# Graph attention: source logit stored twice in each row, a larger-of-two in place of the leaky step and the subtraction, and 68 instead of 72 units kept during the build

## The chip, the core and the metric

The kernel runs on one core of a Trainium2 chip. The metric is the device time of one execution in microseconds (us), the median of the runs. A core has TensorE (PE in the rows; PEld is its weight load), VectorE (DVE), ScalarE (ACT), GpSimd (POOL) and SyncE (SP, which only issues transfers here); each works through its own list of instructions in order, and they meet at semaphores.

## The reference, cut to what matters

A stack of four graph layers over 6,250 nodes with 96 channels and 200,000 edges that are sorted by target; each layer is followed by a residual sum and a layer norm. Only the first layer, an attention with 4 heads of 24 channels, is touched:

```python
h = (x @ W).reshape(n, HEADS, C_HEAD)
a_src = jnp.einsum('nhc,hc->nh', h, att_src)
a_dst = jnp.einsum('nhc,hc->nh', h, att_dst)
e = a_src[src] + a_dst[dst]
e = jnp.where(e > 0, e, NEG_SLOPE * e)          # NEG_SLOPE = 0.2
m = jax.ops.segment_max(e, dst, num_segments=n)
ex = jnp.exp(e - m[dst])
s = jax.ops.segment_sum(ex, dst, num_segments=n)
alpha = ex / (s[dst] + 1e-16)
msg = h[src] * alpha[:, :, None]
out = jax.ops.segment_sum(msg, dst, num_segments=n)
```

The kernel sums the unscaled messages and the exponentials in one pass and divides at the end. In place of the maximum `m` it subtracts a bound per target (`hv`), and it cuts each shifted logit off at 60.

## The kernel before

**Rows.** Nodes stand in 49 blocks of 128. A first projection (`project(0, ...)`, PE lines L656 and L667) gives each node a row of T0 = 100 numbers, its 96 channels and its 4 source logits, which goes to a table in HBM (L433). The 4 target logits and the 4 bounds per node stay on the chip (`there`), split in three bf16 parts.

**Steps.** Edges are taken in 1,616 tiles of 128; a slot is a group of four tiles, and a body is four slots (q = 0 to 3), so the first attention pass has 101 bodies and 404 slots. A unit is eight tiles, half a body.

**Kept rows.** GpSimd gathers the source rows of the first pass from the table by index, one indirect transfer per tile (L628), into one of two buffers of a unit each; SyncE stores each finished unit to a second array in HBM, `fetch` (`keep_unit`, L447), and GpSimd refills that buffer only when the store has landed. There are 202 units. They start right after the projection and go on beside the sort of the edges (34 units) and the gather of its keys (4), beside the build of the edge lists for later layers (72), and the remaining 92 beside the first pass. SyncE's order is fixed: it stores the 72 units of the build's share in a loop, then waits until the build's lists are stored and VectorE has raised `listed`, then issues the row loads of body 0 (`load_rows`, L482), and then alternates one `keep_unit` with the loads of one body (`load_body`, which waits for the messages of the body before).

**The build.** VectorE compares (L1518), PE multiplies (L780, L787), ScalarE copies out (L969) and stores (L961); 68 rounds of four chunks.

**A slot of the first pass** (`body0`). VectorE sums the three parts of target logit and bound, which PE spread to the edges (L1579, `dvals`); makes one-hot rows for a later slot (L1104); adds the source logit of the loaded row (L1584); takes the larger of it and 0.2 times it (L1588, the leaky step); subtracts the bound (L1592); cuts off at 60 (L1597). ScalarE takes the exponential (L956), and VectorE multiplies rows by it (L1559, `messages`). PE sums the messages of the four tiles (L714), and two slots later VectorE adds these sums to the accumulator, one tile after the other since two tiles may have the same target block (`add`, L1125: each waits for the one before through `add_link`). The four adds of the older slot stand in between the logit steps of the present one, in an order written out by hand. At the start of a slot VectorE loads four block offsets into registers (`turn_over`, L378).

Of the kernel before, what the change touches and what calls it, by code (L numbers as in the profile page):

```python
# [27 lines left out]
PARTS0 = 3 * 2 * H0  # L28
T0 = D + H0
NO_NODE = 60000  # L30
# [42 lines left out]
KEPT_SORT, KEPT_KEYS = 34, 4  # L73
KEPT_BUILD = LBODIES + 4
KEYS_AFTER = KEPT_SORT + KEPT_KEYS
# [49 lines left out]
def gnn_stack(nc, ins, out):  # L125
    with ExitStack() as ctx:
# [28 lines left out]
        tab96 = tab[:, 0:NB * D].rearrange("p (w c) -> p w c", w=NB)  # L155
        tab100 = tab[:, 0:NB * T0].rearrange("p (w c) -> p w c", w=NB)
        tab192 = tab[:, :].rearrange("p (w c) -> p w c", w=NB)
# [24 lines left out]
        eps = sb("eps", [P, 1])  # L182
        w0 = sb("w0", [D, D + 2 * H0])
        w1 = sb("w1", [D + 1, D])
# [18 lines left out]
        msg = sb("msg", [P, GROUPS, GROUP, PITCH])  # L203
        dvals = sb("dvals", [P, 2, GROUP, 2 * H0])
        logit = sb("logit", [P, 2, GROUP, H2])
# [191 lines left out]
        def _(sp):  # L397
# [36 lines left out]

            store_table(0, tab100)

# [206 lines left out]
        def _(pe):  # L643
# [25 lines left out]

            project(0, w0, D + 2 * H0)  # L670

# [410 lines left out]
        def _(dve):  # L1082
# [142 lines left out]
            for at_, att in ((D, "L0_gnn_att_src"), (T0, "L0_gnn_att_dst")):  # L1225
                chain(v.tensor_tensor(eattr[0:D, 0, :], w0[:, 0:D], vrow[att][0:D, :], ALU.mult))
                chain(v.tensor_reduce(w0[:, at_:at_ + H0], eattr[0:D, 0, :].rearrange("p (h c) -> p h c", h=H0), AX, ALU.add))
            ready("project0")
            there_flat = there[:, :, :].rearrange("p w c -> p (w c)")
# [5 lines left out]
            project(0, take0)  # L1235
            a_src, a_dst, guard = tab100[:, :, D:T0], there[:, :, 0:H0], there[:, :, H0:]
            chain(v.tensor_reduce(gmax[:, 0, :], a_src.rearrange("p w h -> p h w"), AX, ALU.max))
# [41 lines left out]

            htab = tab100[:, :, 0:D]  # L1280
            by_head = tmp[:, :, :].rearrange("p w (h c) -> p w h c", h=H0)
            hv = heads[:, 0, 0:NB * H0].rearrange("p (w h) -> p w h", w=NB)
            ex_self = accv[:, :, D:D + H0]
            with dve.If(load_far(mybir.EngineType.DVE) > 0):
# [3 lines left out]
                with dve.Fori(0, STEPS, 1) as s:  # L1288
# [8 lines left out]
                    dve.wait_ge(mx_gathered, (s + 1) * 16)  # L1297
                    v.tensor_copy(mx_wide_sb, bc(gath[:, 0, D:T0], P)).then_inc(mx_wide, 1)
                    dve.wait_ge(mx_across, s + 1)
# [20 lines left out]
            chain(v.tensor_tensor(ex_self, self_logit, hv, ALU.subtract))  # L1320
            chain(v.tensor_copy(guard, hv))
            ready("self")
# [228 lines left out]
            for j in range(BANKS_A, 8):  # L1551
                dve.sem_inc(bank_full[j], BUILT)
                dve.sem_inc(bank_free[j], BUILT - 1)
            chain(v.memset(msg[:, :, :, D + H0:D + H0 + 1], 1.0))
            ready("listed")

# [6 lines left out]
            def body0(i, first):  # L1563

                g = (i + 1) * 16 if first else dve.snap((i + 1) * 16)
                now = i * BODY if first else dve.snap(i * BODY)
                prev = None if first else dve.snap(i - 1)
                for q in range(GROUPS):
                    p = (q + 2) % GROUPS
                    pi, ps_, pn = (i, now, now + BODY) if q >= 2 else (prev, now - BODY if not first else None, now)  # L1570
                    old = q >= 2 or not first
                    width = D + H0 + 1
                    if old:
                        w = turn_over(p, pi, ps_ + p * GROUP)
                    dve.wait_ge(fetched[q], g)
                    dve.wait_ge(spread[q], i + 1)
                    parts = ps[:, 1 + q % 2, 0:GROUP * PARTS0].rearrange("p (j k c) -> p j c k", j=GROUP, k=3)
                    dst = dvals[:, q % 2, :, :]
                    v.tensor_reduce(dst, parts, AX, ALU.add).then_inc(link[q][0], 1)  # L1579
                    if old:  # L1580
                        make_onehots(p, pn + p * GROUP)
                    dve.wait_ge(link[q][0], i + 1)
                    lg = logit[:, q % 2, :, 0:H0]
                    v.tensor_tensor(lg, gath0[:, q * GROUP:(q + 1) * GROUP, D:D + H0], dst[:, :, 0:H0], ALU.add).then_inc(link[q][1], 1)  # L1584
                    if old:
                        add(p, 0, pi, w, width)
                    dve.wait_ge(link[q][1], i + 1)
                    v.scalar_tensor_tensor(out=lg, in0=lg, scalar=SLOPE, in1=lg, op0=ALU.mult, op1=ALU.max).then_inc(link[q][2], 1)  # L1588
                    if old:
                        add(p, 1, pi, w, width)  # L1590
                    dve.wait_ge(link[q][2], i + 1)
                    v.tensor_tensor(lg, lg, dst[:, :, H0:2 * H0], ALU.subtract).then_inc(link[q][3], 1)  # L1592
                    if old:
                        add(p, 2, pi, w, width)

                    dve.wait_ge(link[q][3], i + 1)
                    v.tensor_scalar(lg, lg, WINDOW, None, ALU.min).then_inc(logits[q], 1)  # L1597

                    if old:
                        add(p, 3, pi, w, width)  # L1600
                    messages(q, i, H0, C0, 0, gath0)
# [247 lines left out]
```

## Time and profile before

| what | value |
|---|---|
| runs | 6468.43, 6468.08, 6460.73 us; median 6468.08 us |
| the profiled execution's own time | 6465.39 us |
| its span from first to last instruction | 6463.6 us |
| busy over the span | PE 5063.9 us, DVE 4585.0 us, POOL 3259.0 us, ACT 2330.6 us |
| granted TensorE clock, mean | 0.824 |

Busy shares over the whole span mix stages with different limits: the sort (to about 600 us), the build (627 to 1316 us), the first attention pass (1353 to 2466 us), then a streamed layer, the second attention pass and two more streamed layers. Only what lies ahead of 2466 us is touched. So the stage is read by itself, and in it the wait that ends last.

### The profile page before, as it was taken

Reading aid. Unit: us, or ns where it says so; the run is one execution under the profiler, and the core shown is the slowest. Engines: PE = TensorE matmul, PEld = TensorE weight load, DVE = VectorE, ACT = ScalarE, POOL = GpSimd, SP = SyncE. Lnnn points to the kernel's source line nnn. Section 1 sums busy time; section 2 is a strip of 40 time slices with the busy share of each in tenths; the row PEclk is TensorE's granted clock in tenths of the full one; section 3 lists DMA queues with packets and bytes.
Section 4 is the critical chain, followed back from the end, with each engine's and each line's share of the span. In section 5 each row is a group of like instructions: output and inputs, shape, how many; then the busy total and the mean of one; then the engine's idle time right before and its main releaser. Section 6 shows DMA issues by size and latency. Waiting matters only on the chain.

```text
span 6463.6 us, 158718 instructions
## 1 busy us (share of the span) xinstructions
PE 5063.9 (78%) x44050; PEld 4359.9 (67%) x44051; DVE 4585.0 (71%) x13303; ACT 2330.6 (36%) x4186; POOL 3259.0 (50%) x3314
## 2 busy tenths in 40 slices
PE   2112888869999993999788888888888859998997
PEld 2111777758888882777677777777777747776775
DVE  6885999968888888665666666666666666655665
ACT  1001888845555563000444444444444430001000
POOL 5778777776667730000277777777777720000000
PEclk7555999955555555999899999999999969998998
DMA  4223888855555541888344444444444428885886
GB/s 87 68 71 77 291 291 289 291 155 150 148 149 150 148 121 51 268 267 261 103 118 118 117 117 117 117 117 117 117 118 117 118 66 268 267 261 174 267 268 202
DMA packets 758655, 1069.21 MB, mean 165 GB/s; under 512 B 346603, under 2 KB 488587, under 8 KB 758477
## 3 DMA queue, kind: packets, MB, share of 16 engines
q1 hardware_dynamic: 588210, 679.98, 35.1%
q0 software_dynamic: 131200, 245.76, 16.9%
q10 hardware_dynamic: 39168, 142.62, 5.4%
q8 instruction: 27, 0.44, 0.0%
q14 instruction: 50, 0.41, 0.0%
HBM read 831.94 MB, written 235.96 MB: 165 GB/s over the span
## 4 chain that ended last, share of the span: by engine, by line
POOL 39%; PE 27%; issue 16%; DVE 14%; DVEq 3%; ACT 1%; DMA 1%; SPq 0%; POOLq 0%; ACTq 0%
POOL gath L638 24%; POOL kept_rows L628 14%; PE ps L843 14%; PE ps L861 10%; DVE acc L1125 6%; DVEq L378 2%; PE ps L667 2%; DVE onehot L1104 1%; DVE logit L1584 1%; DVE logit L1588 1%; PE ps L656 1%; DVE dvals L1579 1%; DVE logit L1597 1%; DVE logit L1592 1%; POOL tab L615 0%
## 5 line engine op out<-in xcount | busy, mean ns | idle before, releaser
L628 POOL DMA_INDIRECT kept_rows<-table,src_s x1616 | 1642.6, 1016 | 582.9 <-issue 490.8
L638 POOL DMA_INDIRECT gath<-table,src_s x1616 | 1546.6, 957 | 548.7 <-issue 492.4
L714 PE MATMUL ps<-msg,onehot_f 128*128 128x101 f32 (+1 forms) x6464 | 1318.1, 368 | 128.8 <-DVE msg L1559 120.8
L714 PEld LDWEIGHTS ps<-msg,onehot_f 128*128 128x128 f32 x6464 | 1173.1, 272 | 250.5 <-DVE msg L1559 231.8
L843 PE MATMUL ps<-qp,tab 128*128 128x288 bf16 x6120 | 844.7, 287 | 141.9 <-DVEq L1096 141.5
L952 ACT ACTIVATE onehot_f<-onehot 128x512 f32<-128x512 bf16 x808 | 884.7, 1095 | 0.0
L1642 DVE TENSOR_REDUCE msg<-ps 128x96 f32<-128x288 f32 x1473 | 664.8, 451 | 307.3 <-issue 164.2
L1125 DVE TENSOR_TENSOR acc<-acc,ps 128x101 f32 (+1 forms) x3232 | 827.9, 256 | 57.6
L843 PEld LDWEIGHTS ps<-qp,tab 128*128 128x128 bf16 x6120 | 600.4, 98 | 296.5 <-issue 142.2
L1745 DVE TENSOR_TENSOR tab<-gath,ps 128x384 f32<-128x384 f32 x404 | 223.8, 554 | 787.8 <-DMA gath<-table,src_s 779.9
L956 ACT ACTIVATE msg<-logit 128x16 f32<-128x16 f32 (+1 forms) x808 | 179.8, 222 | 1616.9 <-DVE logit L1759 1131.7
L688 PE MATMUL ps<-ident_bf,onehot 128*128 128x128 bf16 x3232 | 405.8, 266 | 351.2 <-DVE onehot L1104 328.4
L969 ACT ACTIVATE tmp<-ps 128x512 bf16<-128x512 f32 x1088 | 598.1, 596 | 80.8 <-PE ps L787 75.5
L1646 DVE TENSOR_TENSOR acc<-acc,msg 128x96 f32 x1473 | 380.4, 258 | 324.2 <-DVE msg L1642 321.4
L861 PE MATMUL ps<-qp,tab 128*128 x4224 | 606.1, 287 | 0.0
L946 ACT ACTIVATE onehot_t<-ps 128x512 bf16<-128x512 bf16 x808 | 503.1, 623 | 16.7 <-PE ps L688 10.3
L688 PEld LDWEIGHTS ps<-ident_bf,onehot 128*128 128x128 bf16 x3232 | 235.0, 114 | 403.0 <-DVE onehot L1104 378.1
L733 PE MATMUL ps<-we,tab 97*128 97x96 f32 x3232 | 480.3, 295 | 21.7 <-ACT tab L984 1.4
L861 PEld LDWEIGHTS ps<-qp,tab 128*128 128x128 bf16 x4224 | 414.4, 98 | 105.5
L733 PEld LDWEIGHTS ps<-we,tab 97*128 97x128 f32 x3232 | 429.1, 206 | 74.5 <-ACT tab L984 74.2
L1559 DVE TENSOR_TENSOR msg<-gath,msg 128x384 f32<-128x384 f32 x808 | 450.0, 557 | 6.9 <-ACT msg L956 5.7
L707 PE MATMUL ps<-qp,onehot_t 128*128 x4848 | 454.4, 210 | 0.0
(262 smaller groups left out, 6524.1 us busy)
## 6 DMA issues: line engine op xcount, KB each, us to landing
tab<-alist SPq DMA_DIRECT2D x612, 320.0 KB
alist<-tmp ACTq DMA_DIRECT2D x272, 512.0 KB
tab<-alist SPq DMA_DIRECT2D x528, 256.0 KB
fetch<-kept_rows SPq DMA_DIRECT2D x202, 400.0 KB
gath<-fetch SPq DMA_DIRECT2D x404, 200.0 KB
eattr<-in_edge_attr SPq DMA_DIRECT2D x1616, 48.0 KB
onehot_f<-alist SPq DMA_DIRECT2D x153, 288.0 KB, 3.2
onehot_f<-alist SPq DMA_DIRECT2D x132, 256.0 KB, 3.6
```

The source lines that it names most:

```text
L628: pool.indirect_dma_start(kept_rows[:, n % 2, t, :], None, table[0], bass.IndirectOffsetOnAxis(ap=src_s[:, s:s + 1], axis=0)).then_inc(gat ...
L638: pool.indirect_dma_start(gath[:, q * GROUP + j, 0:2 * D], None, table[1], bass.IndirectOffsetOnAxis(ap=src_s[:, s:s + 1], axis=0)).then_i ...
L688: m = nc.tensor.transpose(ps[:, 0, :].bitcast(BF16)[:, t * P:t * P + P], onehot[:, q, t // 2, :, t % 2], ident_bf[:, :])
L714: m = mm(ps[:, 6 + q % 2, t * PITCH:t * PITCH + width], onehot_f[:, q, t, :], source(t), start=True, stop=True)
L733: m = mm(ps[:, 4 + q % 2, t * D:(t + 1) * D], eattr_t[:, q % 2, t, :], we[:, :], start=True, stop=True)
L843: m = mm(ps[:, half, 0:3 * D].rearrange("p (n c) -> p n c", n=3), stream[u][:, hi - u * UNIT_PAIRS, :], qp[:, :, hi * PITCH:hi * PITCH + D ...
L861: m = mm(ps[:, j, 0:3 * D].rearrange("p (n c) -> p n c", n=3), stream[u][:, UNIT_PAIRS + n * LG + t, :], qp[:, :, bass.ds(at[n * LG + t], ...
L946: nc.scalar.activation(onehot_t[:, :, :], ps[:, 0, :].bitcast(BF16)[:, 0:GROUP * P].rearrange("p (j e) -> p j e", j=GROUP), ACT.Copy).then ...
L952: nc.scalar.activation(onehot_f[:, q, :, :].rearrange("p (u h) d -> p u d h", h=2), onehot[:, q, :, :, :], ACT.Copy).then_inc(onehot_f_rea ...
L969: nc.scalar.activation(made[:, r, j * 4 * P:(j + 1) * 4 * P], ps[:, j, :], ACT.Copy).then_inc(bank_free[j], 1)
L1125: a = v.tensor_tensor(acc[:, bass.ds(w[t], width)], acc[:, bass.ds(w[t], width)], ps[:, 6 + q % 2, t * PITCH:t * PITCH + width], ALU.add)
L1642: v.tensor_reduce(three[:, side, :], ps[:, j, 0:3 * D].rearrange("p (n c) -> p c n", n=3), AX, ALU.add).then_inc(bank_free[j], 1)
```

## The change

Each row of the table now holds the source logit twice: as it is, and times 0.2. The projection makes the second by four more weight columns, scaled on VectorE ahead of it, so T0 goes from 100 to 104. On the target side `there` holds the target logit minus the bound, and 0.2 times the target logit minus the bound, in place of target logit and bound. Since the larger of y and 0.2 y, less the bound, is the larger of (y less the bound) and (0.2 y less the bound), a slot now adds both pairs in one instruction of 32 numbers per partition and takes the larger of the two halves; leaky step and subtraction are gone. The third and fourth add of the older slot now both stand behind the cut at 60. KEPT_BUILD goes from 72 to 68, so that 106 units are kept ahead of the pass and 96 beside it.

```diff
-T0 = D + H0
+T0 = D + 2 * H0
-KEPT_BUILD = LBODIES + 4
+KEPT_BUILD = LBODIES
...
-            project(0, w0, D + 2 * H0)
+            project(0, w0, D + 3 * H0)
...
+            chain(v.tensor_scalar(w0[:, D + H0:T0], w0[:, D:D + H0], SLOPE, None, ALU.mult))
             ready("project0")
...
-            chain(v.tensor_copy(guard, hv))
+            chain(v.scalar_tensor_tensor(out=guard, in0=a_dst, scalar=SLOPE, in1=hv, op0=ALU.mult, op1=ALU.subtract))
+            chain(v.tensor_tensor(a_dst, a_dst, hv, ALU.subtract))
...
             chain(v.memset(msg[:, :, :, D + H0:D + H0 + 1], 1.0))
+            for q in range(GROUPS):
+                dve.sem_inc(link[q][2], ITERS)
             ready("listed")
...
-                    dst = dvals[:, q % 2, :, :]
-                    v.tensor_reduce(dst, parts, AX, ALU.add).then_inc(link[q][0], 1)
+                    both = both_at[:, q % 2, :, :]
+                    v.tensor_reduce(both, parts, AX, ALU.add).then_inc(link[q][0], 1)
                     if old:
                         make_onehots(p, pn + p * GROUP)
                     dve.wait_ge(link[q][0], i + 1)
-                    lg = logit[:, q % 2, :, 0:H0]
-                    v.tensor_tensor(lg, gath0[:, q * GROUP:(q + 1) * GROUP, D:D + H0], dst[:, :, 0:H0], ALU.add).then_inc(link[q][1], 1)
+                    v.tensor_tensor(both, both, gath0[:, q * GROUP:(q + 1) * GROUP, D:T0], ALU.add).then_inc(link[q][1], 1)
                     if old:
                         add(p, 0, pi, w, width)
                     dve.wait_ge(link[q][1], i + 1)
-                    v.scalar_tensor_tensor(out=lg, in0=lg, scalar=SLOPE, in1=lg, op0=ALU.mult, op1=ALU.max).then_inc(link[q][2], 1)
+                    lg = logit[:, q % 2, :, 0:H0]
+                    v.tensor_tensor(lg, both[:, :, 0:H0], both[:, :, H0:], ALU.max).then_inc(link[q][3], 1)
                     if old:
                         add(p, 1, pi, w, width)
-                    dve.wait_ge(link[q][2], i + 1)
-                    v.tensor_tensor(lg, lg, dst[:, :, H0:2 * H0], ALU.subtract).then_inc(link[q][3], 1)
-                    if old:
-                        add(p, 2, pi, w, width)
-
                     dve.wait_ge(link[q][3], i + 1)
                     v.tensor_scalar(lg, lg, WINDOW, None, ALU.min).then_inc(logits[q], 1)
-
                     if old:
-                        add(p, 3, pi, w, width)
+                        for t in range(2, GROUP):
+                            add(p, t, pi, w, width)
                     messages(q, i, H0, C0, 0, gath0)
```

What moves, on VectorE in the loop of the pass, in slot 1 from the first add of the older slot to the messages (`add_link` ties each add to the one before, `link` one logit step to the next, `exps` the messages to the exponential). Before:

```order
L1125 ISA [waits added2]
L1125 TENSOR_TENSOR acc<-acc,ps 128x101
L1588 SCALAR_TENSOR_TENSOR logit<-logit 128x4x4 [waits link1_1]
L1125 ISA [waits add_link1_0]
L1125 TENSOR_TENSOR acc<-acc,ps 128x101
L1592 TENSOR_TENSOR logit<-logit,dvals 128x4x4 [waits link1_2]
L1125 ISA [waits add_link1_1]
L1125 TENSOR_TENSOR acc<-acc,ps 128x101
L1597 TENSOR_SCALAR logit<-logit 128x4x4 [waits link1_3]
L1125 ISA [waits add_link1_2]
L1125 TENSOR_TENSOR acc<-acc,ps 128x101
L1559 TENSOR_TENSOR msg<-gath,msg 128x4x96 [waits exps1]
```

The same stretch of VectorE after the change:

```order
L1125 ISA [waits added2]
L1125 TENSOR_TENSOR acc<-acc,ps 128x101
L1592 TENSOR_TENSOR logit<-both_at 128x4x4 [waits link1_1]
L1125 ISA [waits add_link1_0]
L1125 TENSOR_TENSOR acc<-acc,ps 128x101
L1596 TENSOR_SCALAR logit<-logit 128x4x4 [waits link1_3]
L1125 ISA [waits add_link1_1]
L1125 TENSOR_TENSOR acc<-acc,ps 128x101
L1125 ISA [waits add_link1_2]
L1125 TENSOR_TENSOR acc<-acc,ps 128x101
L1563 TENSOR_TENSOR msg<-gath,msg 128x4x96 [waits exps1]
```

The cut at 60 now stands ahead of the third add instead of the fourth, and nothing stands between the third and the fourth.

On VectorE in the setup, ahead of the sort, from the bound to the start of the accumulator. Before:

```order
L1319 SCALAR_TENSOR_TENSOR heads<-node,there 128x196
L1320 TENSOR_TENSOR acc<-there,heads 128x49x4
L1321 COPY there<-heads 128x49x4
L1324 TENSOR_TENSOR acc<-tab,acc 128x49x96
L1326 MEMSET acc 128x49
```

And after:

```order
L1320 SCALAR_TENSOR_TENSOR heads<-node,there 128x196
L1321 TENSOR_TENSOR acc<-there,heads 128x49x4
L1322 SCALAR_TENSOR_TENSOR there<-there,heads 128x49x4
L1323 TENSOR_TENSOR there<-there,heads 128x49x4
L1326 TENSOR_TENSOR acc<-tab,acc 128x49x96
L1328 MEMSET acc 128x49
```

A copy of 196 numbers per partition has become two operations of that size. SyncE's order is the same as before but for the width; the loop ahead of the four loads of body 0 makes 34 turns of two stores instead of 36, and the loop behind them 48 instead of 46.

## Rows read from the trace of the kernel before

**Rows 1.** Chain of work that ended last, shares of the span by engine and line:

```profile
POOL 39%; PE 27%; issue 16%; DVE 14%; DVEq 3%; ACT 1%; DMA 1%; SPq 0%; POOLq 0%; ACTq 0%
```

**Rows 2.** Busy us (instructions) per stretch: PE, PEld, DVE, ACT, POOL; granted clock, DMA, GB/s:

```profile
1000.00:1200.00 200.00, 160.66 (x2560) 146.82 (x2557) 188.61 (x161) 177.55 (x331) 148.51 (x156) 1.00 0.86 290
1800.00:2000.00 200.00, 183.70 (x1162) 162.97 (x1161) 176.63 (x802) 119.01 (x218) 140.37 (x147) 0.53 0.55 151
```

**Rows 3.** Chain that ended last, between build and first pass: start, duration, what:

```profile
1344.62 2.43 DMA kept_rows<-table,src_s
1347.22 0.37 SPq L447
1348.00 4.59 DMA gath<-fetch
```

**Rows 4.** Timeline of the same place: start, duration, engine, line, operation [idle before, releaser]:

```profile
1316.14 0.07 DVE L1554 MEMSET msg<- 128x16 f32 x1 [6.92 <-DVEq L1550]
1319.15 0.55 PE L696 MATMUL ps<-qp,onehot_t 128*128 x4 [0.78 <-ACT onehot_t L946]
...
1352.62 0.26 DVE L1579 TENSOR_REDUCE dvals<-ps 128x32 f32<-128x96 f32 x1 [36.41 <-DMA gath<-fetch]
```

**Rows 5.** Timeline of SyncE's stores of units 104 to 109, and one of them alone:

```profile
1294.55 53.04 SPq L447 DMA_DIRECT2D fetch<-kept_rows  x6
...
1304.61 0.37 SPq L447 DMA_DIRECT2D fetch<-kept_rows  x1
```

**Rows 6.** Timeline of one slot of the first pass, VectorE and the exponential:

```profile
1701.72 0.26 DVE L1579 TENSOR_REDUCE dvals<-ps 128x32 f32<-128x96 f32 x1
...
1702.22 0.17 DVE L1584 TENSOR_TENSOR logit<-gath,dvals 128x16 f32<-128x16 f32 x1
1702.31 0.25 DVE L1125 TENSOR_TENSOR acc<-acc,ps 128x101 f32 x1
...
1702.70 0.26 DVE L1125 TENSOR_TENSOR acc<-acc,ps 128x101 f32 x1
...
1702.88 0.17 DVE L1592 TENSOR_TENSOR logit<-logit,dvals 128x16 f32<-128x16 f32 x1
1703.09 0.26 DVE L1125 TENSOR_TENSOR acc<-acc,ps 128x101 f32 x1
1703.27 0.17 DVE L1597 TENSOR_SCALAR logit<-logit 128x16 f32<-128x16 f32 x1
...
1703.47 0.22 ACT L956 ACTIVATE msg<-logit 128x16 f32<-128x16 f32 x1 [1.04 <-DVE logit L1597]
...
1703.49 0.26 DVE L1125 TENSOR_TENSOR acc<-acc,ps 128x101 f32 x1
...
1703.72 0.56 DVE L1559 TENSOR_TENSOR msg<-gath,msg 128x384 f32<-128x384 f32 x1
...
1704.30 0.26 DVE L1579 TENSOR_REDUCE dvals<-ps 128x32 f32<-128x96 f32 x1
```

**Rows 7.** Timeline of VectorE after the last slot: four adds with nothing between:

```profile
2466.87 1.44 DVE L1125 TENSOR_TENSOR acc<-acc,ps 128x101 f32 x4
```

**Rows 8.** Line L1579, one per slot: count, ns min/median/max, first and last start:

```profile
L1579 DVE TENSOR_REDUCE dvals<-ps x345: 256/257/260, 1401.4 to 2348.6; 128x32 f32<-128x96 f32 x173
...
L1579 DVE TENSOR_REDUCE dvals<-ps x39: 256/257/259, 2362.2 to 2464.0; 128x32 f32<-128x96 f32 x39
```

**Rows 9.** Timeline of PE's weight loads: the sums' first load in a slot:

```profile
1706.90 1.78 PEld L714 LDWEIGHTS ps<-msg,onehot_f 128*128 128x128 f32 x8 [0.28 <-DVE msg L1559]
```

**Rows 10.** Waits from 1400 to 2300 us: us in total, times, longest:

```profile
POOL kept_rows L628 <- DMA fetch<-kept_rows: 79.3, 70, 2.0
```

**Rows 11.** Chain that ended last, run-up: a weight column; one of seven projection rounds:

```profile
31.58 0.26 DVE w L1227
...
36.03 3.32 PE ps L667 x14
```

**Rows 12.** Timeline between sort and build: VectorE's wait for the gathered keys:

```profile
596.16 0.18 DVE L1489 TENSOR_SCALAR onehot_f<-tab 128x14 int32<-128x14 int32 x1 [62.51 <-DMA tab<-key_dram,onehot_f]
```

More of the change, by code:

```diff
@@ L155, in gnn_stack @@
         tab96 = tab[:, 0:NB * D].rearrange("p (w c) -> p w c", w=NB)
-        tab100 = tab[:, 0:NB * T0].rearrange("p (w c) -> p w c", w=NB)
+        tab104 = tab[:, 0:NB * T0].rearrange("p (w c) -> p w c", w=NB)
         tab192 = tab[:, :].rearrange("p (w c) -> p w c", w=NB)
@@ L182, in gnn_stack @@
         eps = sb("eps", [P, 1])
-        w0 = sb("w0", [D, D + 2 * H0])
+        w0 = sb("w0", [D, D + 3 * H0])
         w1 = sb("w1", [D + 1, D])
@@ L203, in gnn_stack @@
         msg = sb("msg", [P, GROUPS, GROUP, PITCH])
-        dvals = sb("dvals", [P, 2, GROUP, 2 * H0])
+        both_at = sb("both_at", [P, 2, GROUP, 2 * H0])
         logit = sb("logit", [P, 2, GROUP, H2])
@@ L433, in store_table @@
                     sp.dma_start(dram[:, c * PB:(c + 1) * PB, :], view[:, c * PB:(c + 1) * PB, :]).then_inc(s_table, 16)
-            store_table(0, tab100)
+            store_table(0, tab104)
             sp.wait_ge(s_ready, READY["sort"])
@@ L1235, in _ @@
             project(0, take0)
-            a_src, a_dst, guard = tab100[:, :, D:T0], there[:, :, 0:H0], there[:, :, H0:]
+            a_src, a_dst, guard = tab104[:, :, D:D + H0], there[:, :, 0:H0], there[:, :, H0:]
             chain(v.tensor_reduce(gmax[:, 0, :], a_src.rearrange("p w h -> p h w"), AX, ALU.max))
@@ L1277, in _ @@
             dve.wait_ge(s_wrap, 64)
-            htab = tab100[:, :, 0:D]
+            htab = tab104[:, :, 0:D]
             by_head = tmp[:, :, :].rearrange("p w (h c) -> p w h c", h=H0)
@@ L1297, in _ @@
                     dve.wait_ge(mx_gathered, (s + 1) * 16)
-                    v.tensor_copy(mx_wide_sb, bc(gath[:, 0, D:T0], P)).then_inc(mx_wide, 1)
+                    v.tensor_copy(mx_wide_sb, bc(gath[:, 0, D:D + H0], P)).then_inc(mx_wide, 1)
                     dve.wait_ge(mx_across, s + 1)
```

## The prediction

> **What bounds the kernel now.** I read the chain of waits over the span first: GpSimd carries 39% of it, more than any engine [rows 1]. Its second gather line (L638) belongs to a later layer that the change leaves alone, so two questions stay: where GpSimd's first gathers (L628) hold up the end, and what sets the pace of the first attention pass.
>
> For the first I went to the place where the pass begins. The chain there runs over the gather of kept rows, the landing of the last one, SyncE's store of it at 1347.22 and the four row loads from 1348.00, the first of which lands 4.59 us later [rows 3]. The timeline shows who is ready by then: VectorE's last work of the build is a memset at 1316.14, PE has spread slot 0 by 1319.15 + 0.55 = 1319.7, and then VectorE stands idle for 36.41 us until the loaded rows come at 1352.62 [rows 4]. So the build is over some 31 us before the kept units that SyncE must store ahead of the loads. Its six stores there are units 104 to 109; the second, unit 105, leaves at 1304.61 [rows 5].
>
> For the second, the busy times by stretch: in the pass VectorE is busy 176.63 of 200 us, PE 183.70 at a granted clock of 0.53, near its lower level of 1.2 GHz [rows 2]. PE's larger share doesn't make it the bound: before the sums of a slot its weight loader stands idle and waits for VectorE's messages, 0.28 us in the slot shown [rows 9]. VectorE waits for nobody there [rows 6]; one slot follows the other in 1704.30 - 1701.72 = 2.58 us. While GpSimd gathers, a body takes (2348.6 - 1401.4) / 344 x 4 = 11.01 us; after it is done, (2464.0 - 2362.2) / 38 x 4 = 10.72 us [rows 8].
>
> **Part 1, 68 units instead of 72.** After the change SyncE's loop ends with unit 105, whose store leaves at 1304.61 [rows 5], ahead of the build's end. So the four loads then wait for VectorE's `listed`. That comes after the memset (1316.14 + 0.07) and four counts that the change raises there; a count can hardly take longer than the memset, so I take 4 x 0.07 = 0.3 us. From the end of SyncE's last store to the first load it was 1348.00 - 1347.59 = 0.4 us [rows 3], and I take the same. The load leaves at 1316.9 and lands 4.59 us later, at 1321.5; PE's spread (1319.7) is not late. Against 1352.62 that is 31.1 us. GpSimd is no lighter in the build, since it runs on with two more units in its buffers; I expect no faster build.
>
> The four units move beside the pass, and four more bodies run beside gathers: 4 x (11.01 - 10.72) = 1.2 us lost [rows 8]. SyncE's `keep_unit` stands ahead of the loads of each body, so if GpSimd were late, the loads queued behind it on SyncE would be late too, and VectorE with them. The waits say that GpSimd is the one who waits: 79.3 us in 70 waits for the store of its buffer [rows 10], some 0.9 us for each of the 82 or so bodies in that stretch. At 11.01 us a body it is ahead; it needs about 10.1 us a unit. That cover lasts as long as a body stays above this.
>
> **Part 2, wider rows.** Each projection round has 108 instead of 104 columns: 3.32 us [rows 11] x 4/104 = 0.13, seven times 0.9 us; the scaled column block costs one more small VectorE step like the 0.26 us row [rows 11]. Both delay GpSimd's first gather: 1.2 us on the path. The extra operation of 196 numbers in the setup lies on VectorE ahead of the sort and is hidden: after the sort VectorE waits 62.51 us for keys that GpSimd gathers behind its first 38 units [rows 12]. If that cover were gone, it would cost less than the 0.56 us that the messages' 384 numbers take [rows 6]. The gathers themselves have the same number of rows, 416 instead of 400 bytes each; I cost that at nothing, since a landing is covered by the second buffer. The other end is that a unit takes 4% longer: the 38 units ahead of the keys, at some 10.1 us each (part 1), would then put everything back by 15 us. So part 1 nets 31.1 - 1.2 = 29.9 us at the pass's start.
>
> **Part 3, the slot.** This looks like the main saving and is the smaller one. Two logit steps and an ordering decide it. The four adds start at 1702.31, 1702.70, 1703.09 and 1703.49, 0.39 apart [rows 6]. With nothing between them they are 0.39 apart as well: (1.44 - 0.26) / 3 [rows 7]. So the adds are a chain of their own, each held by the completion of the one before, and the logit steps sit in gaps that are there anyway. Taking the subtraction (1702.88) out of its gap saves nothing by itself. What can be saved is at the end of the slot. The messages start at 1703.72, 0.03 after the exponential ends (1703.47 + 0.22), which began 0.20 after the cut at 60 (1703.27) [rows 6]. After the change the cut stands one add earlier, so the exponential is done 0.39 us sooner, hidden behind the third and fourth add, and what is late next is the fourth add itself. A next instruction starts 0.18 after an add (1702.70 to 1702.88) [rows 6]; now it is 0.23 (1703.49 to 1703.72). That gives 0.055 us. Against it stands the wider sum: behind 16 numbers the add follows after 0.09 (1702.22 to 1702.31), behind 101 something follows after 0.18, about 1 ns a number, so 16 more cost 0.017 and push the whole chain of adds. Net 0.04 us a slot, 404 x 0.04 = 16.2 us, all on the path, since VectorE sets the pace and PE's 0.28 us of slack covers it. The gap from messages to the next slot's first step (1703.72 to 1704.30) hangs on the messages and the register load behind them and stays.
>
> Bounds: if something else holds the messages at their 0.23, the wider sum alone is left, a loss of 404 x 0.017 = 6.9 us; at the other end the subtraction's whole place, start to start 0.21 (1702.88 to 1703.09), is saved: 84.8 us less 6.9.
>
> **The sum.** Made against the profiled execution's own 6465.39 us, which lies 2.7 us below the median of the runs: 6465.4 - 29.9 - 16.2 + 1.2 = 6420.5, so 6420 us. Nothing behind the pass changes; a shift of its end shifts the rest.
>
> **Rivals.** (a) *Only the start is gained.* Either the messages are held otherwise, or GpSimd's pace beside the pass holds the bodies at 11.01 us after all: 6465.4 - 29.9 + 1.2 = 6437, to 6444 with the wider sum on top. For it: 0.055 us is one gap between two rows, and a body now may lie only 0.7 us above what GpSimd needs. Against it: the waits show GpSimd waiting, not VectorE.
> (b) *Each operation counts.* The place of the removed step is saved whole: 6465.4 - 29.9 - 84.8 + 6.9 + 1.2 = 6359. For it: VectorE is the pacing engine and has one instruction fewer of eleven. Against it: rows 7, where the adds don't close up when nothing stands between. The Trainium skill, "VectorE: DVE Perf Modes", under "Rules for kernel authors", says of chained operations to minimize their count rather than their semaphores, since each pays its own flush of the pipe before the next can go; by that rule (b) is the outcome. The trace speaks against it here: a next operation starts 0.09 us after one of 0.17 us, and the chain that counts is made of semaphore waits [rows 6, 7].
> (c) *Slower: the bare tail.* The third and fourth add have lost what stood between them, and the messages now follow an add directly. If the messages have to wait for the fourth add's completion as an add waits for an add, they start 0.39 after it instead of 0.23: 0.16 + 0.017 = 0.18 us a slot more, 72.7 us: 6465.4 - 29.9 + 72.7 + 1.2 = 6509. It decides from 0.07 us a slot, where the 28.7 us gained at the start are eaten. Against it: messages start before the add ends already now (1703.72 against 1703.75) [rows 6].
> (d) *The change doesn't shorten the start as said*: SyncE or GpSimd is late in the first bodies or the wider rows cost their 15 us: half of the start's gain is lost, 6420 + 15 = 6435.
>
> **How the numbers follow.** Forecast (6408 to 6431, the slot's net between 0.01 and 0.07 us) 0.62; (a) 0.17; (d) 0.08; (b) 0.08; (c) 0.05. The likeliest gives 6420. The range takes in the forecast, (a) and (d), with room below for a saving between the forecast and (b): 6402 to 6444. A measurement of this kernel can tell about 0.2%, 13 us, from no change. All but (c) and odd cases in (a) and (d) are faster by more: faster 0.92, within 0.2% 0.04, slower 0.04.
>
> **What would show it.** Right: VectorE's idle ahead of the first L1583 falls from 36 to about 5 us, and that row starts near 1322.7; SyncE's last store of the build's loop precedes the memset; bodies beside gathers take 10.85, later ones 10.56 us; adds stay 0.39 apart, and the messages start 0.18 after the fourth. Wrong: adds that close up (b); messages at 0.23 or more behind the last add (a, c); VectorE's L1583 waiting for row loads within the pass, which would put GpSimd in charge (a).

## The result, and the profile after

| what | before | after |
|---|---|---|
| runs, us | 6468.43, 6468.08, 6460.73 | 6362.52, 6375.57, 6368.63 |
| median, us | 6468.08 | 6368.63 |
| profiled execution's own time, us | 6465.39 | 6362.52 |
| its span, us | 6463.6 | 6360.8 |

The ratio is 0.985, with an interval of 0.9828 to 0.9873: 99.5 us faster. The forecast was 48 us, and the time lies 33 us below the range.

**The start of the pass** answers to [rows 4]. The timeline after the change, SyncE's queue and VectorE (start, duration, engine, line, operation, idle before and its releaser):

```profile
1301.47 0.37 SPq L447 DMA_DIRECT2D fetch<-kept_rows  x1
...
1315.49 0.07 DVE L1556 MEMSET msg<- 128x16 f32 x1 [6.92 <-DVEq L1552]
...
1316.21 3.13 SPq L482 DMA_DIRECT2D gath<-fetch  x4
...
1320.01 0.26 DVE L1583 TENSOR_REDUCE both_at<-ps 128x32 f32<-128x96 f32 x1 [4.45 <-DMA gath<-fetch]
```

SyncE's last store ahead of the loads leaves long before the memset now; the loads leave 0.65 us behind the memset, and the first slot starts at 1320.01 instead of 1352.62: 32.6 us gained.

**The slot** answers to [rows 6]. VectorE's timeline, one slot after the change; the chain of waits through its last part follows:

```profile
1341.39 0.25 DVE L1583 TENSOR_REDUCE both_at<-ps 128x32 f32<-128x96 f32 x1
...
1341.99 0.26 DVE L1125 TENSOR_TENSOR acc<-acc,ps 128x101 f32 x1
1342.16 0.17 DVE L1592 TENSOR_TENSOR logit<-both_at 128x16 f32<-128x16 f32 x1
1342.38 0.26 DVE L1125 TENSOR_TENSOR acc<-acc,ps 128x101 f32 x1
1342.56 0.34 DVE L1596 TENSOR_SCALAR logit<-logit 128x16 f32<-128x16 f32 x1
1342.77 0.65 DVE L1125 TENSOR_TENSOR acc<-acc,ps 128x101 f32 x2
1343.34 0.55 DVE L1563 TENSOR_TENSOR msg<-gath,msg 128x384 f32<-128x384 f32 x1
1343.81 0.26 DVE L1583 TENSOR_REDUCE both_at<-ps 128x32 f32<-128x96 f32 x1
```

```profile
1343.17 0.12 DVE acc L1125
1343.32 0.34 DVEq L378
1343.67 0.10 DVE msg L1563
1343.81 0.09 DVE both_at L1583
```

The slot takes 1343.81 - 1341.39 = 2.42 us; the one of before took 2.58. The adds still start 0.39 apart, and the messages start 0.17 after the fourth (0.23 before). But from the messages to the next slot's first step it is 0.47 us; in [rows 6] it was 0.58. The chain of before at the same place shows the difference. `DVEq L378` is the load of four block offsets into registers, which VectorE's own queue carries out and which stands between the messages and the next slot in its list:

```profile
1703.49 0.26 DVE acc L1125
1703.75 0.03 DVE msg L1559
...
1703.81 0.34 DVEq L378
...
1704.30 0.09 DVE dvals L1579
```

Before, the load begins at 1703.81, 0.09 after the messages start (1703.72, [rows 6]), and the next slot starts 0.15 after its end: the load is on the path. After, it begins at 1343.32, while the fourth add still runs and 0.02 ahead of the messages, and ends under them at 1343.66. From there to the next slot's first step it is 0.15 again, so it only just fits: behind messages with no load at all the next slot comes 0.47 to 0.48 later too (e4 and e6 below). Over all slots, the medians before and after are: from a slot's first step to its first add 0.593 and 0.608, from the fourth add to the messages 0.234 and 0.177, from the messages to the next slot 0.602 and 0.470. The three differences add to 0.174 us, some 70 us in 404 slots; the last of them is 0.132. Behind slot 3, where the loop turns, the load begins later: the gap falls by the same 0.13, from 0.95 to 0.82, and the load stays on the path.

The chain's shares by line over the whole span, first before, then after, can't show this. The register load, L378, falls from 2% to 0% and VectorE's adds, L1125, from 6% to 1%, but mostly because the chain now runs over GpSimd's gathers, L628, through most of the pass, whatever VectorE's steps cost there:

```profile
POOL gath L638 24%; POOL kept_rows L628 14%; PE ps L843 14%; PE ps L861 10%; DVE acc L1125 6%; DVEq L378 2%; PE ps L667 2%; DVE onehot L1104 1%; DVE logit L1584 1%; DVE logit L1588 1%; PE ps L656 1%; DVE dvals L1579 1%; DVE logit L1597 1%; DVE logit L1592 1%; POOL tab L615 0%
```

```profile
POOL gath L638 24%; POOL kept_rows L628 16%; PE ps L843 15%; PE ps L861 10%; DVE onehot_f L1520 4%; DVE gath L1520 3%; PE ps L667 1%; PE ps L787 1%; PE ps L780 1%; DVE acc L1125 1%; PE ps L656 1%; DVE tab L1676 0%; POOL tab L615 0%; DVEq L378 0%; DVE tmp L1167 0%
```

**The pace and its cover** answer to [rows 8] and [rows 10]. The line of a slot's first step after the change (count, ns, first and last start), of two stretches beside gathers and of the end, and two waits from 1400 to 2300 us:

```profile
L1583 DVE TENSOR_REDUCE both_at<-ps x176: 243/257/259, 1401.7 to 1857.2; 128x32 f32<-128x96 f32 x176
```

```profile
L1583 DVE TENSOR_REDUCE both_at<-ps x119: 249/257/259, 1940.2 to 2238.9; 128x32 f32<-128x96 f32 x119
```

```profile
L1583 DVE TENSOR_REDUCE both_at<-ps x18: 249/256/258, 2321.9 to 2364.6; 128x32 f32<-128x96 f32 x18
```

```profile
POOL kept_rows L628 <- DMA fetch<-kept_rows: 2.0, 4, 0.6
DVE both_at L1583 <- DMA gath<-fetch: 0.4, 1, 0.4
```

A body takes 455.5 / 175 x 4 = 10.41 us, then 298.7 / 118 x 4 = 10.13, and 42.7 / 17 x 4 = 10.05 once GpSimd is done; before it was 11.01 and 10.72. GpSimd waited 79.3 us for its buffers [rows 10] and waits 2.0 us now, so its spare time is gone. VectorE still hardly waits for rows: 0.4 us in this stretch, and 2.4 us once more behind it, between 2300 and 2370 us, at the last loads beside gathers.

**The sum of what was gained**, between the two profiled executions (spans 6463.6 and 6360.8, 102.8 us apart): 32.6 at the start; the slots, from the first to the last start, took 2464.0 - 1352.6 = 1111.4 us and take 2364.6 - 1320.0 = 1044.6, which is 66.8; the remaining 3.4 lie behind the pass, which the change doesn't touch.

### The profile page after: what moved, and what is told of

Its sections match the earlier page's. It is cut to its first block, busy times and chain, and to the rows that moved or that the text cites. A ratio compares the mean times of both kernels' runs of the same rounds, so it can differ in the third digit from the quotient of the medians.

```text
span 6360.8 us, 158360 instructions
## 1 busy us (share of the span) xinstructions
PE 4905.4 (77%) x44050; PEld 4234.4 (67%) x44051; DVE 4517.1 (71%) x12901; ACT 2354.3 (37%) x4186; POOL 3269.2 (51%) x3314
## 4 chain that ended last, share of the span: by engine, by line
POOL 40%; PE 29%; issue 15%; DVE 13%; DVEq 1%; ACT 1%; DMA 1%; SPq 0%; ACTq 0%; POOLq 0%
POOL gath L638 24%; POOL kept_rows L628 16%; PE ps L843 15%; PE ps L861 10%; DVE onehot_f L1520 4%; DVE gath L1520 3%; PE ps L667 1%; PE ps L787 1%; PE ps L780 1%; DVE acc L1125 1%; PE ps L656 1%; DVE tab L1676 0%; POOL tab L615 0%; DVEq L378 0%; DVE tmp L1167 0%
## 5 line engine op out<-in xcount | busy, mean ns | idle before, releaser
L628 POOL DMA_INDIRECT kept_rows<-table,src_s x1616 | 1655.6, 1024 | 531.2 <-issue 513.3
L714 PE MATMUL ps<-msg,onehot_f 128*128 128x101 f32 (+1 forms) x6464 | 1211.8, 347 | 172.0 <-DVE msg L1563 169.4
L714 PEld LDWEIGHTS ps<-msg,onehot_f 128*128 128x128 f32 x6464 | 1077.6, 252 | 263.4 <-DVE msg L1563 230.6
L1125 DVE TENSOR_TENSOR acc<-acc,ps 128x101 f32 (+1 forms) x3232 | 830.7, 257 | 87.0 <-DVE acc L1125 0.5
L688 PE MATMUL ps<-ident_bf,onehot 128*128 128x128 bf16 x3232 | 375.7, 250 | 356.5 <-DVE onehot L1104 326.3
L688 PEld LDWEIGHTS ps<-ident_bf,onehot 128*128 128x128 bf16 x3232 | 217.7, 108 | 411.6 <-DVE onehot L1104 375.9
```

The costliest lines, as they stand in the source:

```text
L628: pool.indirect_dma_start(kept_rows[:, n % 2, t, :], None, table[0], bass.IndirectOffsetOnAxis(ap=src_s[:, s:s + 1], axis=0)).then_inc(gat ...
L688: m = nc.tensor.transpose(ps[:, 0, :].bitcast(BF16)[:, t * P:t * P + P], onehot[:, q, t // 2, :, t % 2], ident_bf[:, :])
L714: m = mm(ps[:, 6 + q % 2, t * PITCH:t * PITCH + width], onehot_f[:, q, t, :], source(t), start=True, stop=True)
L1125: a = v.tensor_tensor(acc[:, bass.ds(w[t], width)], acc[:, bass.ds(w[t], width)], ps[:, 6 + q % 2, t * PITCH:t * PITCH + width], ALU.add)
```

## The experiments

Two theories were set against each other for the 66.8 us of the slots: the order (the cut one add earlier lets the messages go out at once, and with them the register load behind them), and the count (one instruction fewer per slot). Times are medians; the ratio is to the kernel before on the same chip. The pace is that of a body from 1400 to 1860 and from 1940 to 2240 us, worked out as above (before: 11.01 and 10.99).

| kernel | median, us | ratio (interval) | pace, us |
|---|---|---|---|
| e1_units68_alone | 6440.48 | 0.9954 (0.9939 to 0.9969) | 11.02, 11.01 |
| e2_units72 | 6385.23 | 0.9867 (0.9845 to 0.9889) | 10.26, 10.28 |
| e3_cut_late | 6439.61 | 0.9954 (0.9942 to 0.9967) | 11.08, 11.07 |
| e5_cut_early_4_steps | 6419.12 | 0.9918 (0.9896 to 0.9940) | 10.48, 10.51 |
| e4_paired_loads | 6465.52 | 1.0019 (1.0009 to 1.0028) | 11.11, 11.09 |
| e6_after_paired | 6380.73 | 0.9888 (0.9869 to 0.9906) | 10.53, 10.55 |
| e7_store_mid_body | 6366.75, one run | none | 10.46, 10.35 |
| e8_after_again | 6362.38 | 0.9859 (0.9841 to 0.9877) | 10.33, 10.21 |
| e9_store_after_slot0 | 6374.28 | 0.9870 (0.9854 to 0.9887) | 10.55, 10.50 |
| e10_after_third | 6360.15 | 0.9839 (0.9823 to 0.9856) | 10.35, 10.17 |
| e11_store_late_in_slot | 6346.17 | 0.9830 (0.9817 to 0.9844) | 10.18, 10.24 |
| e12_after_beside | 6358.32 | 0.9849 (0.9834 to 0.9864) | 10.35, 10.19 |

### The two halves of the change

The kernel before with 68 units alone:

```diff
-KEPT_BUILD = LBODIES + 4
+KEPT_BUILD = LBODIES
```

> The kernel before with 68 instead of 72 units kept in the build, nothing else. Theory A (the gain has two independent parts, 33 us at the start of the pass and 67 us in its slots): the first slot starts near 1320, slots stay at 2.76 us, time 6468 - 33 + 1 = 6436. Rival B (the earlier start is what makes the slots faster, since gathers and bodies then run in another phase): slots go below 2.70 us as well and the time is under 6420.

The change with 72 units (the same line the other way round):

> The changed kernel with 72 units kept in the build again. Theory A: the first slot waits for the kept units until about 1353, slots 2.59 us as in the changed kernel, time 6369 + 33 = 6402. Rival B: slots fall back to 2.76 us and the time is near 6465.

The first slots of the two kernels, e1 first (count, first and last start), then e2 with the idle time before it:

```profile
L1579 DVE TENSOR_REDUCE dvals<-ps x8: 251/258/258, 1318.7 to 1342.6; 128x32 f32<-128x96 f32 x8
```

```profile
1348.06 0.26 DVE L1583 TENSOR_REDUCE both_at<-ps 128x32 f32<-128x96 f32 x1 [33.53 <-DMA gath<-fetch]
```

The 68 units alone start the pass at 1318.7 and give 6471.98 - 6440.48 = 31.5 us, with slots as before. Part 1 of the prediction stands. The other half is not the rest: without the 68 units the first slot comes at 1348.06, 28 us later than in the kernel after, yet the ratio is only 0.0017 worse than that kernel's own 0.985, some 11 us (the intervals leave it between nothing and some 30; the profiled executions lie 24 apart), so the medians leave part of the 28 us unaccounted for. The traces give the halves an overlap of a few us only: from the first to the last start e2's slots take 1039.1 us, those of the kernel after 1044.6 in the profile above and 1040.0 to 1041.9 in its three others (e8, e10, e12). A larger overlap is not shown. What the last group of experiments looks at is why bodies take 10.41 us in the first stretch after the change and 10.26 in e2.

### Order against count

The change, with the cut at 60 put back behind the third add:

```diff
                         add(p, 1, pi, w, width)
+                    if old:
+                        add(p, 2, pi, w, width)
                     dve.wait_ge(link[q][3], i + 1)
                     v.tensor_scalar(lg, lg, WINDOW, None, ALU.min).then_inc(logits[q], 1)
                     if old:
-                        for t in range(2, GROUP):
-                            add(p, t, pi, w, width)
+                        add(p, 3, pi, w, width)
```

> The changed kernel with the cut at 60 back behind the third add, so that only the fourth add stands between it and the messages; the removed logit step stays removed, rows and 68 units stay. Theory A (what saves is that the exponential is done when the messages' turn comes, so that VectorE passes the messages to its engine early and the register load for the next slot runs beside them): messages wait for the exponential again, 0.23 us behind the last add, the register load starts behind them, next slot 0.60 us after the messages, slot back at 2.76 us or 0.02 more; of the gain only the start is left, 6436 to 6444. Rival C (one instruction fewer is what saves): the slots stay at 2.59 us and the time is 6369.

The kernel before, with all its logit steps, and only the cut put ahead of the third add:

```diff
                     v.tensor_tensor(lg, lg, dst[:, :, H0:2 * H0], ALU.subtract).then_inc(link[q][3], 1)
-                    if old:
-                        add(p, 2, pi, w, width)
                     dve.wait_ge(link[q][3], i + 1)
                     v.tensor_scalar(lg, lg, WINDOW, None, ALU.min).then_inc(logits[q], 1)
                     if old:
-                        add(p, 3, pi, w, width)
+                        for t in range(2, GROUP):
+                            add(p, t, pi, w, width)
```

> The kernel before with its four logit steps, its narrow rows and its 72 units, and only the order changed: the cut at 60 directly behind the subtraction, third and fourth add behind it. The cut then waits some 0.2 us for the subtraction with no add between, and the third add is pushed back by about 0.09 us. Theory A: messages 0.18 behind the last add, next slot 0.47 after the messages, slot 0.09 - 0.05 - 0.13 = 0.09 us shorter than before, 404 x 0.09 = 36 us, time near 6432. Rival C (the count of instructions): no instruction is gone and the adds come later, 6468 to 6505.

Busy time and instructions of the engines (us, share, count) on the two pages, e3 first, then e5, and under each the chain at the end of a slot:

```profile
PE 5063.6 (79%) x44050; PEld 4358.8 (68%) x44051; DVE 4556.6 (71%) x12901; ACT 2328.5 (36%) x4186; POOL 3254.7 (51%) x3314
```

```profile
1708.64 0.05 DVE msg L1563
...
1708.73 0.34 DVEq L378
...
1709.21 0.10 DVE both_at L1583
```

```profile
PE 4930.9 (77%) x44050; PEld 4248.5 (66%) x44051; DVE 4545.9 (71%) x13303; ACT 2345.9 (37%) x4186; POOL 3277.2 (51%) x3314
```

```profile
1704.68 0.34 DVEq L378
1705.02 0.10 DVE msg L1559
...
1705.17 0.09 DVE dvals L1579
```

e3 has the lower count (12,901) and the late cut: its messages begin at 1708.62 (the chain takes them up at 1708.64), the load 0.11 after them, and the next slot 0.59 after them. Its time is that of e1, where only the units are changed: the removed instruction by itself gave nothing. e5 has the higher count (13,303) and the early cut: the load begins at 1704.68, 0.02 ahead of the messages (1704.70), and the next slot comes 0.47 after them. It is 6471.98 - 6419.12 = 52.9 us faster than before with not one instruction taken out (36 had been expected). So the order gives the larger part of the gain. The removed subtraction has a part, but only with the new order: in e5 the subtraction and the cut both stand between the second and the third add and push the third to 1.47 us after the slot's first step (medians; 1.38 before, 1.39 after the change); without the subtraction the cut has that gap for itself. A slot of e5 takes 2.633 us on average, one of e2, which keeps the same 72 units, 2.579: 404 x 0.054 = 22 us.

### The register load by itself

The kernel before, with one load of eight offsets in slots 0 and 2 in place of one load of four in every slot:

```diff
-                        w = turn_over(p, pi, ps_ + p * GROUP)
+                        if q % 2 == 0:
+                            w8 = load_blocks(mybir.EngineType.DVE, ps_ + p * GROUP, 2 * GROUP)
+                        w = w8[q % 2 * GROUP:][:GROUP]
+                        dve.wait_ge(summed[p], pi + 1)
```

> The kernel before with its logit steps, order, rows and units; only the register loads of block offsets change: eight at the start of slots 0 and 2 in place of four at the start of each slot, so that no load lies between the messages of slot 0 and slot 1, nor between those of slot 2 and slot 3. Theory A (the register load behind the messages is on the path of a slot): the next first step follows the messages after 0.47 us in those two places in place of 0.60 and more, slot 0 falls from 2.82 to 2.47 us and slot 2 from 2.60 to 2.47, a body is 0.48 us shorter, 101 x 0.48 = 48 us, time near 6424; if eight offsets take longer to load than four, some of it is lost. Rival D (the load is beside the messages anyway and the gap has another cause): slots as before, 6472.

The same edit in the kernel after:

> The changed kernel with the paired register loads of the run before. Theory A with GpSimd as the next bound: in the first half of the pass, where the load behind slot 0 is stretched to 0.64 us, slot 0 falls from 2.67 to 2.43 us, but a body can't go below the 10.05 us that a unit takes GpSimd, so 10 to 15 us are gained: 6355 beside 6369. Rival E (VectorE is still the only bound): every body falls below 9.9 us and the time to 6325 or less. Rival D: no change.

VectorE in e4, messages and first step of a slot without and of one with a load behind it, and the chain over that load:

```profile
1702.04 0.56 DVE L1559 TENSOR_TENSOR msg<-gath,msg 128x384 f32<-128x384 f32 x1
1702.52 0.25 DVE L1582 TENSOR_REDUCE dvals<-ps 128x32 f32<-128x96 f32 x1
...
1704.50 0.56 DVE L1559 TENSOR_TENSOR msg<-gath,msg 128x384 f32<-128x384 f32 x1
1705.34 0.26 DVE L1582 TENSOR_REDUCE dvals<-ps 128x32 f32<-128x96 f32 x1 [0.28 <-issue]
```

```profile
1704.53 0.03 DVE msg L1559
...
1704.60 0.60 DVEq L378
...
1705.34 0.09 DVE dvals L1582
```

Both times missed the expectations, which had taken the load's price as one per load: a load of eight takes 0.60 us, one of four 0.34. But the three sizes make the mechanism visible. Where no load follows, the next slot comes 0.48 after the messages; behind four offsets 0.58 [rows 6]; behind eight 0.84. The first is the distance that the kernel after has behind slots 1 and 2, with a load, and e6 behind its slot 2, without one (medians 0.47). In e6 the load of eight begins early too, but at 0.60 it outlasts what the messages cover, the next slot comes 0.70 after them, and the kernel is 18 us slower than the one after beside it (e8).

e4 also answers a third suspicion. After the change PE's granted clock from 1400 to 2300 us is 0.68 where it was 0.53 (over the execution 0.852 and 0.824), and one could take that for the cause. In e4 it is 0.66 in that stretch (0.845), and e4 was slower than before. A higher clock alone doesn't make the pass faster.

### Where the two halves may overlap

In the first half of the pass a body of the kernel after takes 10.41 us, though its slots allow 10.05. There the register load behind slot 0 takes 0.64 us in the median instead of 0.34, too long to hide. This isn't new: in the kernel before it takes 0.55 behind slot 0 (median, 1330 to 2300 us). SyncE's store of a kept unit leaves in that slot, ahead of the load. One such place in the kernel after, SyncE's queue and the chain (the slot's first step was at 1346.68; the 0.34 of "issue" behind the load is more than usual):

```profile
1347.40 0.41 SPq L447 DMA_DIRECT2D fetch<-kept_rows  x1
```

```profile
1348.62 0.57 DVEq L378
1349.19 0.34 issue
1349.62 0.09 DVE both_at L1583
```

So the store was moved in SyncE's order: behind the row loads of slot 1 (e7), behind those of slot 0 (e9), and, in its old place, held until VectorE's fourth add of the body's slot 0 (e11). The first diff is that of e7 (in e9 it says `q == 0`), the second that of e11. e8, e10 and e12 are the kernel after itself, beside them.

```diff
-            def load_body(i):
+            def load_body(i, unit=None):
                 for q in range(GROUPS):
                     sp.wait_ge(msgs[q], i)
                     load_rows(q, i)
+                    if unit and q == 1:
+                        keep_unit(*unit)
...
-                    keep_unit(sp.snap(k + KEPT_AHEAD // 2), half)
-                    load_body(sp.snap(k * 2 + (1 + half)))
+                    load_body(sp.snap(k * 2 + (1 + half)), (sp.snap(k + KEPT_AHEAD // 2), half))
```

```diff
+                    body = sp.snap(k * 2 + (1 + half))
+                    sp.wait_ge(added[2], body)
                     keep_unit(sp.snap(k + KEPT_AHEAD // 2), half)
-                    load_body(sp.snap(k * 2 + (1 + half)))
+                    load_body(body)
```

> The changed kernel with SyncE's store of a kept unit issued after the row loads of slot 1 instead of ahead of those of slot 0; nothing else. If the store is what stretches the register load behind slot 0 in the first half of the pass (median 0.64 us there, 0.34 elsewhere), that load falls to 0.34 and the one behind slot 2 or 3 rises; bodies of the first half stay near 10.35. If something else stretches it, slot 0 stays at 2.67 us.

> The changed kernel once more, unchanged, so that the paired loads can be compared with it on one chip: 6369, slots of 2.59 us.

> The changed kernel with SyncE's store of a kept unit issued behind the row loads of slot 0, one slot later than in the changed kernel and one earlier than in the run with the store behind slot 1. In the second half of the pass GpSimd already holds the store back by some 2.5 us, and there no register load is stretched. Theory: with the store there from the first body on, the loads behind all slots stay near 0.34 us, bodies beside gathers take 10.05 to 10.2 us throughout, and some 45 bodies of 10.35 us gain 0.25 us each: 11 us, time near 6352 where the changed kernel takes 6363. Rival: wherever the store stands it meets some register load, bodies stay at 10.35 to 10.5 us and the time at 6363 or a little more.

> The changed kernel unchanged, beside the run with the store behind slot 0 on the same chip: slots of 2.59 us, 6363 to 6369.

> The changed kernel in which SyncE's store of a kept unit, in its old place ahead of the row loads of a body, also waits for the fourth add of VectorE's slot 0, so that it leaves about 2.25 us into the slot instead of 0.76. In the changed kernel stores that leave 0.7 to 1.1 us into a slot stretch the register load of that slot (which begins near 1.85), those that leave after 1.9 us don't. Theory: no stretched register load behind slot 0, bodies beside gathers at 10.05 to 10.2 us from the first on, where GpSimd's units are the bound; some 45 bodies gain 0.25 us: 11 us against the unchanged kernel beside it. Rival: the store meets the next slot's load instead and nothing is gained.

> The changed kernel unchanged, beside the run above on the same chip: first half of the pass 10.35 to 10.6 us a body, second half 10.05 to 10.2; 6360 to 6369.

In e7 the long load moved from slot 0 (0.34 now) to slot 2 (0.79 in the median from 1400 to 1860 us). In e9, where the store left 0.93 to 1.04 us into slot 1, the load behind slot 1 took 0.84 in the median, in both stretches, and the kernel's median lies 14 us above that of the one after beside it (e10; the intervals just overlap): a miss for the theory that one slot later will do. In e10, stores that left 0.44 to 0.81 us into a slot went with loads of 0.57 to 0.95, while those that left at 0.10 to 0.15 or from 1.8 on went with 0.34 to 0.38. In e11 the load behind slot 0 took 0.34 to 0.35 in every body. Its line and that of e12 from 1330 to 1625 us:

```profile
L1585 DVE TENSOR_REDUCE both_at<-ps x116: 243/254/259, 1335.5 to 1624.1; 128x32 f32<-128x96 f32 x116
```

```profile
L1583 DVE TENSOR_REDUCE both_at<-ps x113: 243/257/259, 1331.2 to 1622.8; 128x32 f32<-128x96 f32 x113
```

288.6 / 115 x 4 = 10.04 us a body against 291.6 / 112 x 4 = 10.41. e11's median is 12 us below that of the kernel after beside it (6346.17 and 6358.32), the fastest of all. That is at the edge of what the runs tell apart: five runs from 6343.1 to 6351.7 against four from 6347.7 to 6361.3, and the two intervals overlap. It doesn't last, either: from 1625 us on e11's bodies lengthen to some 10.5 for a while: there the stores leave early in slot 1, and the loads behind it take up to 0.89.

The stores drift because GpSimd's lead is used up. SyncE's queue in the kernel after, the last row load of a body and the store behind it, early and late in the pass:

```profile
1544.83 0.33 SPq L482 DMA_DIRECT2D gath<-fetch  x1
1545.37 0.41 SPq L447 DMA_DIRECT2D fetch<-kept_rows  x1
...
2102.03 0.33 SPq L482 DMA_DIRECT2D gath<-fetch  x1
2105.86 0.41 SPq L447 DMA_DIRECT2D fetch<-kept_rows  x1
```

Early on the store leaves 0.54 us behind the load, so its unit was ready; later it leaves 3.83 behind it. From the end of a unit's last gather to its store it is 8.7 us in the kernel before (median, 1500 to 2240), 5.4 in the kernel after from 1500 to 1600 us and 1.8 from 1940 on, and 1.7 in e2 throughout; in e11, with its faster bodies, it is down to 2.1 from 1600 to 1700. In the build, where SyncE has nothing else to wait for, it is 1.9. So up to some 1900 us VectorE sets the pace of the kernel after, long loads included; then the stores wait for GpSimd.

Two things stay open. Why a store lengthens a register load on another engine was not tried. And some of GpSimd's gathers lengthen in the same bodies (from 0.95 to between 1.06 and 1.33 us, one to three of the eight of a unit); why isn't known.

## Why the prediction was wrong

It got the change of the two places right and missed a third, so the term of the slot came out as 16 us and was 67.

- **Part 1 held.** Forecast 29.9 us at the pass's start, measured 32.6, and 31.5 by e1. VectorE's idle ahead of the first step fell to 4.45 us, as forecast. The 2.7 us between: the run-up's 1.2 (part 2) didn't show, the loads left 0.7 earlier since the build ended 0.65 earlier, and the rows were there 3.80 us after that instead of 4.59.
- **The cover of GpSimd went nearly whole.** Part 1 put GpSimd's need at 10.1 us a unit, good as long as a body stays above it. Bodies came down to 10.05 to 10.4, and the 79.3 us of waiting to 2.0. It nearly sufficed: from 1400 us to the pass's end VectorE waits 2.8 us for rows. In e2, whose pass begins right behind the last unit kept ahead of it, VectorE waits 15.5 us for rows between 1400 and 2300 us. There is no cover left.
- **Part 3, the adds, held.** They stay 0.39 apart; the removed subtraction saves nothing by itself (e3 beside e1); the messages start 0.177 behind the fourth (forecast 0.18), the wider sum costs 0.015 (forecast 0.017). These net 0.042 us a slot, 17 us, as forecast.
- **The step that failed** is the last sentence of that part: that the gap from messages to the next slot's first step "hangs on the messages and the register load behind them and stays". What hangs on the load doesn't stay when the load can begin earlier. The prediction asked what is late next at the messages, and found the fourth add; it did not ask the same of the load that stands behind the messages in VectorE's list. That is 0.132 us a slot, 53 us in 404. (e5's 52.9 us is the same figure by chance: the order there also brings the messages 0.057 closer to the fourth add and loses 0.09 at the third.) The row that would have told it was on the page: 3% of the chain for `DVEq` [rows 1], of which 2%, some 129 us or 0.3 us in each of 404 slots, is the load of L378. A load of 0.34 us with 0.3 a slot on the chain is one that nothing hides. And the view that gave [rows 10] has `DVE dvals L1579 <- issue: 52.0, 125, 0.7`: VectorE, which "waits for nobody" in the one slot of [rows 6], stood idle 52 us ahead of 125 first steps, held by no other engine.
- **The Trainium skill** bears on that step. "Perfetto Trace Analysis", under "DVE / Act Engine Instruction", has an instruction pushed into a wait queue, where it waits for its semaphores, and the sequencer free for the next one as soon as that is done. By that alone the load could have begun while the messages still waited for their exponential. The trace doesn't agree for this place: before, the load begins 0.09 us after the messages have started, in e3 0.11 after, and only where their semaphore is up early does it begin ahead of them. So here an instruction that waited for its semaphore held back the load behind it; why, no run shows.
- **The rivals.** (a), (c) and (d) did not come. (b) gave the nearest time, 6359, for a reason that did not hold: its rule ("Rules for kernel authors" in the Trainium skill's "VectorE: DVE Perf Modes") counts operations, and e3 has the lower count without a gain, e5 the old count with 52.9 us. That the time came out near 6359 is luck for it. The range left (b) out at 0.08 and made room between it and the forecast only halfway; its bound for a slot came from the removed step's place, and none from the gap behind the messages, which was costed at no change without a row that hides or holds it.

## What to carry to other kernels

When an operation comes to wait less, look at everything behind it in its engine's list: here the register load, and behind slot 3 the loop's turn with it, began only when the messages were handed on, and that gain was larger than the messages' own (0.13 and 0.06 us a slot). The share of an engine's own queue in the chain of waits (here `DVEq L378`, 2%) is the price of such steps, and it is worth dividing by the number of turns before a slot is costed. Such work of a fixed length hides under an operation only if it ends early enough for the next step: here a load of 0.34 us just did, one of 0.60 did not.

## What the runs showed of the hardware that was not expected

- A register load of four offsets takes 0.34 us, of eight 0.60, so two of four, 0.68 together, cost little more than one of eight, and hide better (e4, e6).
- It began 0.02 to 0.04 us before the messages ahead of it in the list where their semaphore was up early, and 0.09 to 0.11 after their start where it was not (medians of slots 0 to 2, after and before).
- Loads of four grew where SyncE's store of a kept unit had left in the same slot: in all traces together 0.72 us in the median (up to 1.02) where the store left 0.4 to 1.1 us after the slot's first step, never over 0.35 where it left after 1.8, and never over 0.49 in slots without a store.
- A gather of 128 rows takes GpSimd 1.25 us from start to start, with rows of 416 bytes as with rows of 400 (medians 1.252 and 1.251).
